# Two late results of the sparse lookup among the attention's rows, and the first fetched group's first parts ahead of the first mask

## The diff under test

- The last fetched result (head 1, last 342 tokens) and the last dense result (head 7, last 342 tokens) are no longer worked out at the end of `memory`. They become four units in the attention's order ("tokens" and "keysT" for each), placed after columns 1 and 4 of the second and third groups of head 0, in the attention's ring of three PSUM banks. `kvT`, `kvF`, `k2` and the scales are kept across the stages for this. GpSimd's split of a head's values waits for that head's late result.
- `memory` ends after the last section's sums are copied out.
- The causal mask is loaded with the later weights in `front` and not at the start of `attention`.
- The first 8 of the 24 parts of fetched group 0 go before VectorE's first mask; the other 16 are spread over the steps that had 24, and the exponential of this group comes at step 12 at the earliest.
- Beside the turns of section 0 stand 4 units of the prologue and not 6, the first two ahead of the turn and no longer behind it.

```diff
--- before.py
+++ after.py
@@ -869,6 +869,7 @@
 FETCHED_HEADS = 2
 FETCHED = [(h, c) for h in range(FETCHED_HEADS) for c in range(NU)]
 DENSE = [(h, c) for h in range(FETCHED_HEADS, H) for c in range(NU)]
+LATE_JOBS = [("fetched", len(FETCHED) - 1), ("dense", len(DENSE) - 1)]
 SECTIONS, H_DENSE, ROW_HEADS = len(DENSE), H - FETCHED_HEADS, FETCHED_HEADS
 NP = KT // 2
 
@@ -878,7 +879,8 @@
 SECOND_PIECES = {0: ('shift', 'drop', 'inner'), 1: ('smax', 'sdrop', 'snext'), 2: ('bound', 'parts'), 3: ('scale',), 4: ('low',)}
 SECOND_ROOTS_AT, SECOND_LOW_AT, FIRST_TURNS = 3, 5, 4
 
-BEFORE_ROOTS, BESIDE_TURNS = 20, 6
+BEFORE_ROOTS, BESIDE_TURNS = 20, 4
+PARTS_AHEAD, FIRST_EXPS = 8, 12
 ROOTS_AT, HIGH_AT, LOW_AT = 14, 15, (2, 3)
 
 TURN_AT, TURN_TILES = {2: 0, 5: 1}, ((0, 1), (2,))
@@ -929,7 +931,7 @@
         wanted.append((units[BLOCKS_IN * g] - PAIRS_AHEAD if g else FIRST_PAIRS, "pairs", g))
         summed = units[BLOCKS_IN * (g + 1) - 1] // NP + 1
         wanted.append((NP * summed + (FETCH_RESULT_AT if summed < SECTIONS else SUM_OUT_AT + 1), "result", ("fetched", g)))
-    wanted.sort()
+    wanted = sorted(job for job in wanted if job[2] not in LATE_JOBS)
     free = 0
     while wanted:
         at, kind, of = wanted.pop(0)
@@ -944,12 +946,13 @@
 
     parts, exps = {}, {}
     for g, end in enumerate(pairs):
+        begun = 0 if g else PARTS_AHEAD
         first = pairs[g - 1] + BEHIND if g else 0
-        for k, part in enumerate(FETCH_PARTS):
-            at = first + k * (end - first) // len(FETCH_PARTS)
+        for k, part in enumerate(FETCH_PARTS[begun:]):
+            at = first + k * (end - first) // (len(FETCH_PARTS) - begun)
             parts.setdefault(at, []).append((g, *part))
             if part[0] == "less_best":
-                exps[at + BEHIND] = g
+                exps[max(at + BEHIND, FIRST_EXPS)] = g
         parts.setdefault(end + BEHIND, []).append((g, "pairs", 0))
     return parts, exps
 
@@ -979,12 +982,11 @@
 
         stk = sb("stk", [P, 2, 3, 5, 2, 32], F16)
         stack = sb("stack", [128, 2, 4, C3], F16)
-        scale = sb("scale", [P, 4, 3])
+        scale = keep["scale"]
 
         WW = 4
         ww = sb("ww", [128, WW, 2, C3])
-        kvT = sb("kvT", [128, C3])
-        k2 = sb("k2", [P, 3, 2, D])
+        kvT, k2 = keep["kvT"], keep["k2"]
 
         f_t8, f_at, f_key = sb("f_t8", [P, 3, 2, BEST]), sb("f_at", [P, 3, 2, BEST], U32), sb("f_key", [P, 3, 2, BEST])
         f_row, f_rtmp = sb("f_row", [P, 3, NROW]), sb("f_rtmp", [P, 3, NROW])
@@ -993,14 +995,14 @@
         f_c16, f_c_at, f_c_no = sb("f_c16", [P, 3, TOPK]), sb("f_c_at", [P, 3, TOPK], U32), sb("f_c_no", [P, 3, TOPK], F16)
         f_first, f_second, f_picked = (sb(n, [P, 3, TOPK]) for n in ("f_first", "f_second", "f_picked"))
         f_less, f_rz = sb("f_less", [P, 3, TOPK]), sb("f_rz", [P, 3])
-        f_scale = sb("f_scale", [P, 4, 3])
+        f_scale = keep["f_scale"]
 
         after_keys = pkeys[0:P, :, :, :].rearrange("p a k n -> p (a k n)")
         n_spread = 2 * 3 * SHARE * TOPK
         f_spread = after_keys[:, 0:n_spread].rearrange("p (w t r k) -> p w t r k", w=2, t=3, r=SHARE)
         f_pick = after_keys[:, n_spread:n_spread + 2 * 3 * TOPK].rearrange("p (w t k) -> p w t k", w=2, t=3)
         f_index, f_w = sb("f_index", [128, 2, BLOCKS_IN], U32), sb("f_w", [128, 2, BLOCKS_IN, SHARE])
-        kvF = sb("kvF", [128, 2, BLOCKS_IN * SHARE])
+        kvF = keep["kvF"]
         within, block_of, own = keep["within"], keep["block"], keep["own"]
         number = keep["number"]
         psS = ps("psS", [128, 6, 512])
@@ -1025,7 +1027,8 @@
         f_parts, f_exps = fetch_plan(pairs_at)
         jobs = [of for kind, of in uses.values() if kind == "result"]
         job_no = {job: n for n, job in enumerate(jobs)}
-        END, STEPS = SECTIONS * NP, max(uses) + TURN_BEHIND + 1
+        END = SECTIONS * NP
+        STEPS = max(END + SUM_OUT_AT, max(uses) + TURN_BEHIND) + 1
         block = ctx.enter_context(nc.Block())
 
 
@@ -1200,8 +1203,8 @@
             prologue_part(range(half))
             pe.wait_ge(s_id, 1)
             for k in range(TURNS):
+                prologue_part(beside_turns[k])
                 turn(0, k)
-                prologue_part(beside_turns[k])
             pe.wait_ge(s_ring_used, half)
             sums(0)
             sums(1)
@@ -1325,9 +1328,10 @@
             prologue_part(range(BEFORE_ROOTS, half))
             low(0, 0)
             low(0, 1)
+            prologue_part(beside_turns[0])
             for k in range(TURNS):
                 from_turn(0, k)
-                prologue_part(beside_turns[k])
+            prologue_part(beside_turns[1])
             for m in range(STEPS):
                 s, j = divmod(m, NP)
                 if m < END:
@@ -1561,6 +1565,8 @@
                     for what in whats:
                         if what not in begun and what[:-1] not in begun:
                             piece(s, what)
+            for part in FETCH_PARTS[:PARTS_AHEAD]:
+                fetch_part(0, *part)
             for m in range(STEPS):
                 s, j = divmod(m, NP)
                 if m < END:
@@ -1598,6 +1604,7 @@
 
     groups = [(h, g) for h in range(H) for g in range(NU)]
     order = [("query", 0, u) for u in range(NU)] + rows(0, 0)
+    late = [(kind,) + job for job in LATE_JOBS for kind in ("tokens", "keysT")]
     waiting, ended = [], []
 
     def product():
@@ -1614,6 +1621,8 @@
                 order.append(ahead[done])
                 done += 1
             order.append(("col", h, g, j))
+            if late and n and j in (1, 4):
+                order.append(late.pop(0))
             waiting.append(("pv", h, g, j))
             if len(waiting) > PRODUCT_BEHIND:
                 product()
@@ -1642,7 +1651,7 @@
             row_no[unit[1], unit[2]] = len(row_no)
         if unit[0] == "col":
             col_no[unit[1:]] = len(col_no)
-        if unit[0] in ("col", "out"):
+        if unit[0] in ("col", "out", "tokens", "keysT"):
 
             slot[unit] = len(slot)
 
@@ -1654,6 +1663,11 @@
         return slice((max(j, 3 * g) - 3 * g) * P, C3)
 
     in_ring, in_slot = list(ring), list(slot)
+    kvT, kvF, k2 = keep["kvT"], keep["kvF"], keep["k2"]
+
+    def late_place(of):
+
+        return LATE_JOBS.index(of), (FETCHED if of[0] == "fetched" else DENSE)[of[1]]
 
     with ExitStack() as ctx:
         sb, ps, sem = pool_of(ctx, nc, "attn")
@@ -1667,12 +1681,14 @@
         ex_hi, ex_lo = sb("ex_hi", [P, NEX, C3], F32R), sb("ex_lo", [P, NEX, C3], F32R)
         v2 = sb("v2", [P, 2, NI, 2, D], F32R)
         oT = sb("oT", [2 * D, 2, C3])
-        wo, causal = sb("wo", [2 * D, H, D]), sb("causal", [P, P])
+        wo, causal = sb("wo", [2 * D, H, D]), keep["causal"]
 
         rs, rz, yh = sb("rs", [P, 2, NU, 3, NU]), sb("rz", [P, 3]), sb("yh", [P, 2, 3, D])
         y = sb("y", [P, NI, D])
         psR, psB, psO = ps("psR", [128, RING, 512]), ps("psB", [128, TURNS, 512]), ps("psO", [128, 512])
-        s_wo, s_mask = sem("output_weights_in"), sem("mask_in")
+        s_wo = sem("output_weights_in")
+        s_late_kv, s_late_scaled, s_late_keys = sem("late_tokens_ps"), sem("late_scaled"), sem("late_keysT_ps")
+        s_late_hi, s_late_lo = sem("late_keysT_rounded"), sem("late_keysT_split")
         s_bf, s_ring, s_exp, s_q_hi, s_q = sem("bf16_set"), sem("ring_ps"), sem("exps"), sem("queries_rounded"), sem("queries_split")
         s_max, s_chain, s_neg = sem("chunk_max"), sem("dve_chain"), sem("row_max")
         s_v2_hi, s_v2 = sem("values_rounded"), sem("values_split")
@@ -1692,7 +1708,6 @@
 
         @block.sync
         def _(sp):
-            sp.dma_start(causal[:, :], t["causal"]).then_inc(s_mask, 16)
             for k in range(2):
                 sp.dma_start(wo[k * D:(k + 1) * D], t["wo"]).then_inc(s_wo, 16)
             for u in range(NU):
@@ -1713,6 +1728,10 @@
                 if h >= 2:
 
                     pool.wait_ge(s_pv, cols_end(NU * (h - 2) + NU - 1))
+                for of in LATE_JOBS:
+                    n, (late_h, _) = late_place(of)
+                    if late_h == h:
+                        pool.wait_ge(s_late_scaled, 3 * (n + 1))
                 hi, lo = v2[:, h % 2, :, 0, :], v2[:, h % 2, :, 1, :]
                 v.tensor_copy(hi, vall[:, h, :, :]).then_inc(s_v2_hi, 1)
                 pool.wait_ge(s_v2_hi, h + 1)
@@ -1742,6 +1761,10 @@
                     old = in_slot[slot[unit] - TURNS]
                     if old[0] == "col":
                         pe.wait_ge(s_ex, col_no[old[1:]] + 1)
+                    elif old[0] == "tokens":
+                        pe.wait_ge(s_late_scaled, 3 * (late_place(old[1:])[0] + 1))
+                    elif old[0] == "keysT":
+                        pe.wait_ge(s_late_lo, late_place(old[1:])[0] + 1)
                     else:
                         pe.wait_ge(s_yh, grp[old[1:]] + 1)
 
@@ -1765,6 +1788,9 @@
                         i, kc = unit[2:]
```

(43 more changed lines are left out.)

## The computation

```python
def _L1_ffn_ref(x, Wq_pk, pk_keys, Wq, keys_table, values_table, Wo):
    ...
    q = (x @ Wq).reshape(b, n, HEADS, DIM) * DIM ** (-0.5)
    kv_scores, indices = _pk(x, Wq_pk, pk_keys)      # top 16 of the pair sums, softmax
    offsets = jnp.arange(HEADS, dtype=indices.dtype) * NUM_KV
    ind = indices + offsets[None, None, :, None]
    k = jnp.einsum('bnhk,bnhkd->bnhd', kv_scores, keys_table[ind])
    v = jnp.einsum('bnhk,bnhkd->bnhd', kv_scores, values_table[ind])
    sim = jnp.einsum('bihd,bjhd->bhij', q, k)
    ...
    attn = jax.nn.softmax(sim, axis=-1)
    out = jnp.einsum('bhij,bjhd->bhid', attn, v)
    out = out.transpose(0, 2, 1, 3).reshape(b, n, HEADS * DIM)
    return out @ Wo
```

## Where the time went without the edit

| | us |
|---|---|
| median of 3 runs | 939.85 (938.42 to 943.65) |
| the profiled execution, its own time | 936.84 |
| its slowest core's span | 935.0 (cores: 923.1 to 935.0) |

### One profiled run, no edit

One profiled execution on the slowest core, in us unless ns is written; L12 is line 12 of the kernel. 1 busy time (PEld: TensorE's weight loads), 2 busy tenths in 40 slices (PEclk: granted clock), 3 DMA queues, 4 the chain that ended last, 5 costly groups with the idle time before them and its releaser, 6 DMA issues. The chain is left out here.

```text
span 935.0 us, 14816 instructions; the slowest of 8 cores (923.1 to 935.0 us)
## 1 busy us (share of the span) xinstructions
PE 842.4 (90%) x4668; PEld 605.9 (65%) x4668; DVE 705.1 (75%) x2196; ACT 533.7 (57%) x1315; POOL 364.7 (39%) x400
## 2 busy tenths in 40 slices
PE   6699888788898999999999999999999688888886
PEld 3377764555565666666766676676766467777775
DVE  1647777499896898899889788877745277888885
ACT  1318843755554565655565555565555377777775
POOL 8335751000365555455555455555550101111111
PEclk9879997999998999999999999999999889999999
DMA  9600000002113111311131113111110000000000
GB/s 222 180 1 1 1 1 1 0 1 91 28 43 127 41 38 37 124 39 36 37 125 38 32 34 130 38 35 37 38 37 9 14 1 1 1 2 1 1 1 12
DMA packets 13377, 38.31 MB, mean 41 GB/s; under 512 B 6490, under 2 KB 6653, under 8 KB 12404
## 3 DMA queue, kind: packets, MB, share of 16 engines
q0 software_dynamic: 9776, 19.45, 7.6%
q1 hardware_dynamic: 3524, 17.93, 6.0%
HBM read 37.09 MB, written 0.26 MB: 40 GB/s over the span
## 5 line engine op out<-in xcount | busy, mean ns | idle before, releaser
L1224 PE MATMUL memory_psKV<-memory_sb_ww,kept_sb_table 128*128 128x342 f32 x1152 | 438.3, 472 | 0.0
L1104 POOL DMA_INDIRECT memory_sb_fetched<-in_rows_dram,memory_sb_f_index x258 | 252.0, 977 | 304.5 <-PE memory_psKV L1198 125.2
L1568 DVE SCALAR_TENSOR_TENSOR memory_sb_ww<-memory_psS,memory_sb_ww 128x684 f32<-128x684 f32 x288 | 248.0, 863 | 76.4 <-ACT memory_sb_ww L1335 62.0
L1335 ACT ACTIVATE memory_sb_ww<-memory_psS 128x684 f32<-128x684 f32 x288 | 215.6, 750 | 119.7 <-PE memory_psS L1158 107.8
L1224 PEld LDWEIGHTS memory_psKV<-memory_sb_ww,kept_sb_table 128*128 128x128 f32 x1152 | 188.6, 192 | 20.1
L1158 PE MATMUL memory_psS<-memory_sb_stack,kept_sb_sel 128*128 128x342 f16 x576 | 131.3, 310 | 11.3 <-DVE memory_sb_ww L1568 10.8
L1198 PEld LDWEIGHTS memory_psKV<-memory_sb_f_w,memory_sb_fetched 128*128 128x128 f32 x516 | 98.5, 191 | 51.5 <-issue 1.3
L1158 PEld LDWEIGHTS memory_psS<-memory_sb_stack,kept_sb_sel 128*128 128x128 f16 x576 | 53.2, 99 | 73.9 <-issue 36.8
L1842 ACT CAST attn_sb_ex_hi<-attn_psB 114x342 fp32r<-114x342 f32 x144 | 58.2, 409 | 45.4 <-PE attn_psB L1783 44.1
L1863 DVE TENSOR_TENSOR attn_sb_ex_lo<-attn_psB,attn_sb_ex_hi 114x342 fp32r<-114x342 f32 x144 | 63.3, 453 | 26.6 <-ACT attn_sb_ex_hi L1842 24.3
L1198 PE MATMUL memory_psKV<-memory_sb_f_w,memory_sb_fetched 128*128 128x8 f32 x516 | 73.6, 215 | 0.0
(11 more groups left out here) (338 smaller groups left out, 1386.2 us busy)
## 6 DMA issues: line engine op xcount, KB each, us to landing
kept_sb_table<-in_table_dram SPq DMA_DIRECT2D x6, 2048.0 KB
memory_sb_fetched<-in_rows_dram,memory_sb_f_index POOLq DMA_INDIRECT x258
front_sb_xt<-in_x_dram SPq DMA_DIRECT2D x4, 544.0 KB, 12.4
kept_sb_table<-in_w_dram SPq DMA_DIRECT2D x2, 512.0 KB, 17.7
front_sb_wsp<-in_L_tok_W_dram SPq DMA_DIRECT2D x1, 630.0 KB
front_sb_hid_apart<-in_w_dram POOLq DMA_DIRECT2D x1, 512.0 KB, 14.1
kept_sb_table<-in_wq_dram SPq DMA_DIRECT2D x2, 256.0 KB, 20.8
kept_sb_pkeys<-in_pkeys_dram POOLq DMA_DIRECT2D x1, 512.0 KB, 19.3
```

Of the source, the lines that this page charges most:

```text
L1104: v.indirect_dma_start(fetched[:, n % RING, :], None, t["rows"], bass.IndirectOffsetOnAxis(f_index[:, g % 2, b:b + 1], 0)).then_inc(s_fetc ...
L1224: mm = pe.matmul(psKV[:, 0:C3], tab[:, h % 2, kt, :], ww[:, m % WW, k, :], start=False, stop=(kt == KT - 1))
L1335: act.activation(ww[:, m % WW, :, :], bank(m), ACT.Exp).then_inc(s_exp, 1)
L1568: v.scalar_tensor_tensor(ww[:, m % WW, :, :], bank(m), -SHIFT, ww[:, m % WW, :, :], ALU.is_ge, ALU.mult).then_inc(s_weight, 1)
```

## Expected

TensorE was taken to fill the longest stage, VectorE to pace the opening. Seam 9 less 3.5 for moved work plus 1 for the clock gives 6.5; with 4.5 from the opening, 11 us off 939.85: 929 us, between 923.5 and 935.5.

## Timing with the edit

Run time went down by 1.0%.

| | before | after |
|---|---|---|
| median | 939.61 us (19 runs) | 930.71 us (19 runs) |
| ratio to before, 95% interval | 1 | 0.990 (0.9874 to 0.9925) |
| profiled execution, slowest core's span | 935.0 us | 929.2 us |
| cores of that execution | 923.1 to 935.0 us | 910.3 to 929.2 us |

A forecast was written before the change was run, and what follows sets the result against it.

The forecast's parts named there:

- the opening: Start of the lookup, where VectorE sets the pace: 6 us gained, of which 4.5 us were counted.
- the clock: At the passage into the attention: a shorter pause gives back 1 us of TensorE's ten microseconds at half clock.
- pause at the seam: Between lookup and attention: the first attention matmul comes some 1.8 us after the last copy of sums, saving 9 us.
- guests' work in the attention: In the attention: the two moved results' transposes, scalings, casts and splits enter busy rows and cost 3.5 us.
- The eight parts moved ahead of the first mask: Before the lookup's first mask: eight parts taking about 4.5 us fit into VectorE's 7.01 us of idle time.
- an earlier first mask: Start of the lookup: turns no longer behind two pairs of score matmuls bring the first mask forward by 1.5 us.
- The discount of 1.5 us: In the lookup's opening: only 4.5 of 6 us counted, as TensorE later fills some steps alone.
- The other side: Rival: attention stalls 3 us or more at four units, opening only moves its wait to TensorE; 943 us, no separate chance.

## Looking back

### Why the prediction came out right, and which of its steps were off

The kernel went from 939.61 to 930.71 us; 929 was forecast, between 923.5 and 935.5. The direction and the time were right, but two of the four terms were not: the opening was put too small, the clock had the wrong sign. They partly cancelled, so that the time came within 2 us of the forecast is in part luck.

**Main cause.** The change took 16.9 us off the two ends of the lookup (7.1 in the opening, where VectorE had stood idle, and 9.8 at the passage into the attention, where TensorE mostly had), and the attention became 7.9 us longer: about 4 us for the two results that it now works out (the guests), the rest because TensorE's clock is halved in it for longer. 16.9 - 7.9 = 9.0 us by the stages that the change touches (medians of eight cores), 8.9 measured. With the opening's part alone the kernel took 933.70 against 939.65 us, and with the passage's part alone 935.71: 5.95 and 3.9 us, together 9.9 us, in line with 8.9 within their intervals.

| term | forecast | measured |
|---|---|---|
| pause at the seam | -9 | -9.8 |
| guests' work in the attention | +3.5 | +4 |
| TensorE's clock | -1 | +4 |
| opening | -4.5 | -7.1 |
| sum | -11 | -9 |

**The seam.** The forecast read it off two lines: the last copy of sums and the attention's first matmul. Whatever stood between them was the two results and a mask waiting for its load, and the next start was put 1.8 us after the copy. From copy to matmul it took 11.6 us and now takes 1.8. The 0.8 us are small change: the forecast counted from the end of the last copy, 10.9 us before, and left 1.8 of it; counted so, 1.2 us were left (copy ended at 737.76, matmul at 738.97).

**The guests' work.** Forecast were 3.5 us, a little less than ScalarE's share of about 4 us, ScalarE being busy 14.9 of 20 us in those rows. The changed attention takes 190.1 us on a core with no half clock (from the line through 32 cores of the four kernels with guests: the changed one, the one with the old opening, the one with the pause filled and the one with the guests later), and 186.1 with the guests left out (line through 8 cores): 4.0 us. The size was nearly right, but it is not ScalarE's time alone. Between two cores with the same clock, one with the guests and one without, the attention differs by 3.6 us; TensorE is busy 2.1 us longer, mostly for the guests' twelve transposes, and idle 1.5 us longer. The forecast named the twelve transposes, but only ScalarE's part had a figure. One such wait is plain in the trace: ScalarE works in program order here, the six scalings stand in front of the next exponentials, and TensorE waited 1.60 us for a bank that an exponential frees. With the guests put one and three groups later, a core with 3.4 us of half clock still took 190.9 us, so a later place had no more room for them. No run moved the transposes and the scalings apart.

**The clock, the step that failed.** The forecast saw that before the change TensorE idled at the seam and was at half clock for ten microseconds (13.7 by the clock records), and concluded that a shorter pause would give 1 us back. But 7.6 to 9.2 of the 13.7 us had lain in the seam, with only 4.4 to 6.1 us in the attention. After the change 1.8 us without a matmul, followed by the attention's first steps, were still enough to halve the clock within 2 us of its start on seven of eight cores. Behind the first guest's stall it was halved again on six, for 17.1 to 20.5 us in all, every one of them inside the attention. Two runs show both causes. With twelve matmuls that nobody needs laid across the pause no core fell at the start, and the attention took 191.8 us instead of 195.3. Without the guests no core fell a second time, and it took 187.3. The price is read from the cores themselves: over the 32 cores with guests the attention takes 190.1 us plus 0.28 us for each us of half clock, between 0 and 20.5. At 20.5 us that is 5.7 us. What the part in the old seam cost was not measured apart; it went with the seam's 9.8 us.

The Trainium skill, "TensorE: Matmul & The Clock Gate", section Terms, estimates the penalty of throttled time as that time times (1 - K/N), half of it at half clock. The trace does not agree, and the measurement decides, 0.28 here: between a core with no half clock and one with 20.5 us of it, in the same execution, TensorE's busy time in the attention rose from 161.5 to 169.1 us, and its idle time fell from 28.8 to 26.9.

**The opening.** The eight parts moved ahead of the first mask, 4.5 us of VectorE, and an earlier first mask, 1.5 us, were forecast, and a quarter of the 6 us taken off because TensorE might become the limit. It did not. VectorE was 98% busy from the first mask to the end of section 0 before and after, and its work of 41.64 us fell to 37.15 us while TensorE's 33.5 us had room in both; the stretch lost 4.8 us. The first mask comes 2.3 us sooner in the median, 1.5 to 2.8 by core. The discount of 1.5 us was the larger mistake: the forecast showed one stretch of 4 us, where the whole section had to be looked at. The mask's 1.5 us was the smallest gain of any core.

**The other side.** That the guests would stall the attention by 3 us or more at each of four units, 12 us in all, and the opening bring nothing (943 us), was wrong in both halves: the guests cost 4.0 us, about 1 us each, and the opening alone made the kernel 5.95 us faster. The attention gave back 7.9 us, more than the forecast's 2.5, but through the clock, which the rival did not name.

**What stays open.** Why the same stretch of 17 sections takes 496 to 509 us on different cores of one execution, before and after, is open; it sets the slowest core and hides differences of a few us in the whole time. Which of the eight cores keeps its clock after a pause of 1.8 us was not settled either. The load of the mask was not put back alone, and in the opening the eight parts and the reordered turns were not run apart.

### What to carry to other kernels

Work moved off a barrier into the next stage was paid there in full here, half of it as TensorE's own transposes, half as waiting: count the guest's work on the engine that sets the pace, and look at what stands behind the guest in the other engines' queues, not only at their mean busy share. When a pause is shortened, ask whether the clock still falls behind it, and in which stage that half clock then lies: here 13.7 us, 7.6 to 9.2 of them in the old seam, became 17.1 to 20.5 us on six of eight cores, all in the next stage. And judge a change at two seams by landmarks in the trace, core by core, for the slowest core's span carries the noise of everything between.

### What was not expected of the hardware

- After 1.8 us without a matmul the clock was halved within 2.3 us of the attention's start on 29 of 32 cores (the four kernels with that pause); with the pause filled down to 0.3 us, on none of eight.
- Half clock cost 0.28 us per us in the attention, from 0 to 20.5 us; 30 of 32 cores lie within 0.6 us of that line, the furthest 1.3 us off it.
- Cores of one execution that run the same program differ by what their clock does: the attention took 190.3 us on one core and 196.0 on another.
